# Windowed attention and a depthwise convolution: the order of small steps in each slot, and the last tail buffer

**Profiler page.** One profiled execution on the slowest core, in us unless ns is written; L12 is line 12 of the kernel. 1 busy time (PEld: TensorE's weight loads), 2 busy tenths in 40 slices (PEclk: granted clock), 3 DMA queues, 4 the chain that ended last, 5 costly groups with the idle time before them and its releaser, 6 DMA issues.

```text
span 947.3 us, 36946 instructions; the slowest of 8 cores (928.3 to 947.3 us)
## 1 busy us (share of the span) xinstructions
PE 900.0 (95%) x15846; PEld 734.6 (78%) x15846; DVE 777.6 (82%) x1261; ACT 722.3 (76%) x1350; POOL 678.3 (72%) x930
## 2 busy tenths in 40 slices
PE   5899999999999899999999999999999999999996
PEld 4778888887778787877878778888888778787863
DVE  3266566679998899989989899788898899889886
ACT  0576666679987898879977887778778799779664
POOL 0554544577878877888778777777768888787656
PEclk9899999999999999999999988888889999999998
DMA  7600003000130004000130004000000000000112
GB/s 160 205 3 3 3 2 105 2 7 26 36 114 31 17 29 131 30 27 21 40 110 31 17 29 128 23 21 26 20 29 30 18 30 29 19 31 26 38 52 104
DMA packets 18739, 42.73 MB, mean 45 GB/s; under 512 B 2960, under 2 KB 15760, under 8 KB 17680
## 3 DMA queue, kind: packets, MB, share of 16 engines
q1 hardware_dynamic: 18432, 40.11, 13.6%
q10 hardware_dynamic: 144, 0.26, 0.1%
HBM read 20.64 MB, written 19.73 MB: 43 GB/s over the span
## 4 chain that ended last, share of the span: by engine, by line
PE 46%; POOL 24%; DVE 11%; issue 10%; ACT 7%; DMA 2%; SPq 0%; POOLq 0%; DVEq 0%; ACTq 0%
PE psR L457 18%; PE psO L457 8%; POOL yt L1023 8%; PE psS L484 6%; POOL P L1001 5%; POOL sT L994 5%; PE psS L524 5%; DVE psC L1361 4%; PE psO L541 4%; PE psR L628 3%; POOL xts L1010 2%; ACT prod L843 2%; DMA Xm<-in_x 1%; ACT PT L784 1%; DVE sT L1239 1%
## 5 line engine op out<-in xcount | busy, mean ns | idle before, releaser
L1023 POOL TENSOR_TENSOR yt<-yt,prod 128x448 f32<-128x448 f32 (+1 forms) x232 | 243.0, 1052 | 29.2 <-ACT prod L843 7.4
L1361 DVE SCALAR_TENSOR_TENSOR psC<-x1m,weff,psC 128x392 f32<-128x392 f32 (+1 forms) x378 | 232.4, 615 | 12.6 <-ACT psC L804 10.0
L994 POOL TENSOR_TENSOR sT<-sT,mx 128x392 f32<-128x392 f32 x192 | 156.5, 843 | 115.2 <-DVE mx L1246 114.8
L1001 POOL TENSOR_TENSOR P<-P,rc 128x392 f32<-128x392 f32 x192 | 157.6, 850 | 69.2 <-DVE rc L1261 68.8
L457 PE MATMUL psR<-xn,wm 128*128 128x400 f32 x384 | 169.7, 524 | 5.1 <-ACT qm L750 4.0
L457 PE MATMUL psR<-wm,xn 128*128 128x192 f32 x512 | 140.8, 358 | 2.6 <-ACT km L753 1.6
L843 ACT ACTIVATE prod<-x1t,weff 128x448 f32<-128x448 f32 (+1 forms) x232 | 134.7, 629 | 2.4 <-POOL yt L1023 1.1
L1239 DVE TENSOR_TENSOR sT<-psS,BM 128x1176 f32<-128x1176 f32 x64 | 88.3, 1380 | 55.2 <-PE psS L484 55.0
L1254 DVE TENSOR_REDUCE sm<-P 128x24 f32<-128x1176 f32 x64 | 88.1, 1376 | 54.4 <-ACT P L775 53.0
L457 PE MATMUL psR<-xts,wth 128*128 128x400 f32 x192 | 130.0, 677 | 0.0
L457 PE MATMUL psO<-om,wm 128*128 128x392 f32 x256 | 116.0, 536 | 10.8 <-DVE ots L1268 10.5
(11 more groups left out here) (137 smaller groups left out, 1914.4 us busy)
## 6 DMA issues: line engine op xcount, KB each, us to landing
Xm<-in_x SPq DMA_DIRECT2D x7, 1568.0 KB, 8.4
out<-ym SPq DMA_DIRECT2D x48, 196.0 KB, 2.0
Xt<-in_x SPq DMA_DIRECT2D x16, 392.0 KB, 10.0
out<-yt SPq DMA_DIRECT2D x23, 224.0 KB, 2.3
out<-ym SPq DMA_DIRECT2D x10, 224.0 KB, 2.6
Xm<-in_x SPq DMA_DIRECT2D x4, 392.0 KB, 11.2
out<-yt SPq DMA_DIRECT2D x7, 140.0 KB, 1.8
out<-Xm SPq DMA_DIRECT2D x2, 252.0 KB, 2.3
```

The source lines that it names most:

```text
L994: TT(v, v, per_window(mx[:, u, :]), ALU.subtract).then_inc(centred, 1)
L1001: TT(v, v, per_window(rc[:, u, :]), ALU.mult).then_inc(probs, 1)
L1023: TT(acc, acc, product(q, i), ALU.add).then_inc(conv_p, 1)
L1361: v_.scalar_tensor_tensor(out=out, in0=v, scalar=weff[:, n % 2, 0, tap:tap + 1], in1=acc, op0=ALU.mult, op1=ALU.add).then_inc(conv_m, 1)
```

**Starting point.**

| what | us |
|---|---|
| time, median of 3 runs | 958.37 (943.76 to 968.41) |
| the profiled execution, its own time | 949.09 |
| its span on the slowest core, core 3 | 947.3 (clock 0.953) |
| span of core 0 | 928.3 (clock 0.984) |
| TensorE busy | 900.0 (95%) |
| VectorE busy | 777.6 (82%) |
| ScalarE busy | 722.3 (76%) |
| GpSimd busy | 678.3 (72%) |
| one tap of the main convolution on VectorE (mean of 378) | 0.615 |

**Task.**

```python
def _L0_conv_ref(x, qkv_w, qkv_b, proj_w, proj_b, rel_table):   # shifted 7x7 windows, 6 heads of 32
    xs = jnp.roll(x, (-SHIFT, -SHIFT), axis=(1, 2))
    ...
    qkv = (xw @ qkv_w + qkv_b).reshape(B, NW, L, 3, NH, HD)
    attn = jnp.einsum('bwihd,bwjhd->bwhij', q, k)
    attn = attn + bias[None, None] + mask[None, :, None]
    attn = jax.nn.softmax(attn, axis=-1)
    out = jnp.einsum('bwhij,bwjhd->bwihd', attn, v).reshape(B, NW, L, C)
    out = out @ proj_w + proj_b
    ...
def _L1_conv_ref(x, w, b):                                      # depthwise 3x3, SAME, 192 channels
    ...
# x is (64, 56, 56, 192) in float32; _gn is a group norm over 32 groups of 6 channels
x = x + _L0_conv_ref(_gn(x), ...)
x = x + _L1_conv_ref(_gn(x), ...)
```

**Change tried.** TensorE makes the first product (query) before the projection. VectorE does a tap ahead of each residual, moves the low half of the attended values (`o_lows`) forward in the third slot of an image and that slot's input statistics into the next one, and gathers the second norm's statistics at the end of its slot; the addition of the projection bias to the means goes from VectorE to GpSimd. GpSimd does its small arithmetic and the padding before it normalises the probabilities; in the slot that pads, the tail adds come last, and the copies of columns are made two slots earlier. The last tail step gets a buffer in Xm of its own. At the start, the tail loads of image 0 are issued by ScalarE, TensorE runs fewer warming matmuls (`keep_busy`), and the tail statistics are taken strip by strip. The core of the diff:

```diff
@@ -341,6 +341,12 @@
             base = (img - 1) % NX * XS + (9 * is_tail + tap) * 128
             return Xm[:, base:base + 128]
 
+        def tail_y(img, q):
+            if (img, q) == (IMAGES - 1, STEPS - 1):
+                base = (IMAGES - 1) % NX * XS + sum(j[3] for j in LATE) * WW
+                return Xm[:, base:base + tail_rows(q) * WW]
+            return yt[:, q % 2, 0:tail_rows(q) * WW]
+
         def piece_bank(p):
             return psC[:, 0, 0:PIECE_ROWS * WW] if p == PIECES - 1 else psS[:, p, 0:PIECE_ROWS * WW]
 
@@ -357,17 +363,14 @@
         @block.sync
         def _(sp):
 
-            half, pair = PIX // 2, 2 * TOK
+            pair = 2 * TOK
 
             def first_main(i):
                 sp.dma_start(Xm[:, i * pair:(i + 1) * pair], x[0, 0:128, i * pair:(i + 1) * pair]).then_inc(x_first[i], 16)
 
             first_main(0)
-            first_main(1)
-            for p0, c0 in ((0, 0), (64, half)):
-                sp.dma_start(Xt[p0:p0 + 64, 0:half], x[0, 128:192, c0:c0 + half]).then_inc(x_first_tail, 16)
-            first_main(2)
-            first_main(3)
+            for i in range(1, 4):
+                first_main(i)
             for dst, src in ((wf[0:64, :], wqkv[128:192, :]), (wf[64:128, :], wqkv[128:192, :]),
                              (wm[:, :], wqkv[0:128, :]), (vec[:, :], vecs), (cw[:, :, :], convw),
                              (b0[0:64, :, :], bias[0:64, 0:UNITS, :]), (b0[64:128, :, :], bias[64:128, UNITS:HEADS, :]),
@@ -426,7 +429,7 @@
                 else:
                     sp.wait_ge(conv_p, 8 * (made(IMAGES - 1, 2 * q) + 1))
                 sp.dma_start(y_tail[IMAGES - 1, :, q * TAIL_STEP * WW:(q * TAIL_STEP + tail_rows(q)) * WW],
-                             yt[:, q % 2, 0:tail_rows(q) * WW]).then_inc(stored_t[q % 2], 16)
+                             tail_y(IMAGES - 1, q)).then_inc(stored_t[q % 2], 16)
 
             for k in range(len(EARLY) + 1):
                 store_job(k)
@@ -634,7 +637,7 @@
                 e1, e2 = stage(n, r, LAG_PROJ + 1), stage(n, r, LAG_PROJ + 2)
                 if (n, r) == (-1, STRIPS - 1):
                     fold()
-                    keep_busy(4)
+                    keep_busy(3)
                 if (n, r) == (0, 0):
 
                     pe.wait_ge(w_low, 1)
@@ -649,11 +652,11 @@
                     scores(*s)
                 if (n, r) == (IMAGES, 1):
                     transpose_probs(*o)
+                if live(*b):
+                    qk(*b, 0)
                 if live(*e):
                     project(*e, 0)
                     project(*e, 1)
-                if live(*b):
-                    qk(*b, 0)
                 if live(*o) and (n, r) != (IMAGES, 1):
                     transpose_probs(*o)
                 if n == IMAGES and r in (0, 2):
@@ -668,8 +671,6 @@
                     convolve(4)
                 if closes(*a1):
                     averages(0, a1[0], 0, b)
-                    if a1[0] == 0:
-                        keep_busy(3)
                 if closes(*a2):
                     averages(0, a2[0], 1, b)
                 if live(*b):
@@ -694,6 +695,8 @@
         def _(act):
             A = nc.scalar.activation
             act.dma_start(G[:, :, :], gavg).then_inc(groups_loaded, 16)
+            for p0, c0 in ((0, 0), (64, PIX // 2)):
+                act.dma_start(Xt[p0:p0 + 64, 0:PIX // 2], x[0, 128:192, c0:c0 + PIX // 2]).then_inc(x_first_tail, 16)
 
             def split_weights():
                 act.wait_ge(consts, 16 * CONSTS)
@@ -830,10 +833,13 @@
                 if share == 0 and q == 0 and n == IMAGES - 1:
                     act.wait_ge(edges_tail, 7)
                 if share == 0:
-                    if g >= 2:
+                    if (n, q) == (IMAGES - 1, STEPS - 1):
+
+                        act.wait_ge(resid, 4 * ALL)
+                    elif g >= 2:
 
                         act.wait_ge(stored_t[q % 2], 16 * ((STEPS_DONE + q if n == IMAGES - 1 else g) // 2))
-                    A(yt[:, q % 2, 0:tail_rows(q) * WW].rearrange("p (a b) -> p a b", b=WW), shifted(TAPS[0]),
+                    A(tail_y(n, q).rearrange("p (a b) -> p a b", b=WW), shifted(TAPS[0]),
                       ACT.Identity, scale=weff[:, n % 2, 1, TAPS[0]:TAPS[0] + 1], bias=b2[:, n % 2, 1:2]).then_inc(prods, 1)
                 for i in (2 * share, 2 * share + 1):
 
@@ -1013,7 +1019,7 @@
             def add_products(n, r, share):
 
                 q, g = r // 2, made(n, r)
-                acc = yt[:, q % 2, 0:tail_rows(q) * WW]
+                acc = tail_y(n, q)
                 for i in (2 * share, 2 * share + 1):
 
                     pool.wait_ge(prods, 9 * g + i + 2)
@@ -1028,6 +1034,8 @@
             def second_moments(k, n):
 
                 pool.wait_ge(taken[k], upto(2, n, 1, IMAGES - 1))
+                if k:
+                    pool.wait_ge(gathered[1], upto(4, n, 4, IMAGES - 1))
                 TT(dv[:, k, :], mv[:, k, :, 0], avg[:, k, 0, :], ALU.add).then_inc(gn[k], 1)
                 after(k, n, 1)
                 TT(t2[:, k, :], dv[:, k, :], dv[:, k, :], ALU.mult).then_inc(gn[k], 1)
@@ -1085,6 +1093,17 @@
                 copy(x1tail(n, 64, 128, 30, 1, 0, XW), x1tail(n, 0, 64, 1, 1, 0, XW)).then_inc(fixed, 1)
                 fixes(12)
 
+            def columns(n):
+                copy = nc.gpsimd.tensor_copy
+                pool.wait_ge(resid, upto(4, gidx(n, STRIPS - 1), 4))
+                copy(x1main(n, 1, MAIN_ROWS - 2, 1, 3), x1main(n, 1, MAIN_ROWS - 2, 57, 3)).then_inc(fixed, 1)
+                copy(x1tail(n, 0, 128, 1, TAIL_ROWS - 2, 1, 3), x1tail(n, 0, 128, 1, TAIL_ROWS - 2, 57, 3)).then_inc(fixed, 1)
+
+            def means_with_bias(n):
+                pool.wait_ge(bias_ready, 3)
+                pool.wait_ge(gathered[1], upto(4, n, 3, IMAGES - 1))
+                TT(mv[:, 1, :, 0], mv[:, 1, :, 0], bp[:, :], ALU.add).then_inc(gathered[1], 1)
+
             def pads(n, part):
 
                 copy = nc.gpsimd.tensor_copy
@@ -1101,9 +1120,6 @@
                 if part:
                     return rows(n, R, C, fill, fixes, copy)
                 after(1, n, 11)
-                pool.wait_ge(resid, upto(4, gidx(n, STRIPS - 1), 4))
-                copy(x1main(n, 1, R - 2, 1, 3), x1main(n, 1, R - 2, 57, 3)).then_inc(fixed, 1)
-                copy(x1tail(n, 0, 128, 1, C - 2, 1, 3), x1tail(n, 0, 128, 1, C - 2, 57, 3)).then_inc(fixed, 1)
                 fixes(1)
                 fill(x1main(n, 0, R, 0, XW)[:, :, 0:58:57], R, 2, 0)
                 fixes(2)
@@ -1144,20 +1160,15 @@
                     centre(*s, 0)
                     centre(*s, 1)
                     centre(*s, 2)
+                if closes(*e1):
+                    means_with_bias(e1[0])
                 if tail_streamed(*c1):
                     add_products(*c1, c1[1] % 2 * 2 + 1)
-                if tail:
-                    add_products(*c, c[1] % 2 * 2 + 0)
                 if closes(*e3) and e3[0] < IMAGES - 1:
                     pads(e3[0], 0)
-                if live(*s):
-                    normalise(*s, 0)
-                    normalise(*s, 1)
-                    normalise(*s, 2)
-                if live(*m):
-                    if live(*s):
-                        pool.wait_ge(probs, upto(3, gidx(*s), 3))
-                    low_tail(*m)
+                    pads(e3[0], 1)
+                elif tail:
+                    add_products(*c, c[1] % 2 * 2 + 0)
                 if e1 == (IMAGES - 1, STRIPS - 1):
                     tail_columns()
                 if closes(*e1):
@@ -1168,8 +1179,18 @@
                     input_norm(a2[0])
                 if closes(*e2):
                     conv_weights(e2[0])
-                if closes(*e3) and e3[0] < IMAGES - 1:
-                    pads(e3[0], 1)
+                if live(*s):
+                    normalise(*s, 0)
+                    normalise(*s, 1)
+                    normalise(*s, 2)
+                if live(*m):
+                    if live(*s):
+                        pool.wait_ge(probs, upto(3, gidx(*s), 3))
+                    low_tail(*m)
+                if closes(*e1) and e1[0] < IMAGES - 1:
+                    columns(e1[0])
+                if closes(*e3) and e3[0] < IMAGES - 1 and tail:
+                    add_products(*c, c[1] % 2 * 2 + 0)
 
                 if (n, r) == (-1, STRIPS - 1):
                     tables()
@@ -1337,8 +1358,6 @@
                 else:
                     v_.bn_aggr(mv[:, 1, 0, :], st2[:, 0, 0:9, :]).then_inc(gathered[k], 1)
                     v_.bn_aggr(mv[:, 1, 1, :], st2[:, 1, 0:5, :]).then_inc(gathered[k], 1)
-                    dve.wait_ge(gathered[k], upto(4, n, 3, IMAGES - 1))
-                    v_.tensor_tensor(mv[:, 1, :, 0], mv[:, 1, :, 0], bp[:, :], ALU.add).then_inc(gathered[k], 1)
 
             def convolve(n, r, i):
 
@@ -1373,21 +1392,21 @@
                 if live(*s):
                     add_bias(*s)
                     maxima(*s)
```

(23 more changed lines are left out.)

**Outcome.** Slower: a run takes 3.5% more time than it did.

The changed kernel takes 982.5 us (median of 6 runs) against 958.9 for the kernel before in the same comparison: a ratio of 1.035, 95% interval 1.022 to 1.047. It is slower, where 945 us was forecast. The medians are over all runs, and every ratio is of the mean times of those runs in which no die stood long at a lower clock (976.1 us in three runs against 943.4 in two), so that it is not the quotient of the medians. The profiled execution's slowest core spans 979.6 us, core 3 of it 952.6, and the cores' mean clocks lie between 0.950 and 0.983.

What follows compares the result with a forecast made beforehand. TensorE was taken to set the pace of the steady slots with little slack. Gains of 9 (middle) + 3.5 (end) + 1 (start) = 13.5 us took 958.4 to 945 us, with 8 chances in 10 between 926 and 962.

Steps and rivals of the forecast that it cites:

- The query product covers the wait for the low half of the attended values: Full-clock slots under convolution: product ahead of the projection covers 3.4 us in 400 us; ScalarE, waiting 24.8 us, starts exponentials sooner.
- VectorE stays over 90% busy, so most waits only change owner; of the 22 us that TensorE idles under convolution at full clock 9 are gained: Full-clock slots under convolution, some 500 us: reordering gains 9 of 22 us of TensorE idle, a judgement.
- the whole budget: TensorE idle in full-clock slots under convolution: 500 x 0.045 = 22 us; faster by over 2% needs nearly all, chance 0.32.
- Throttled stretches gain nothing: Stretches granted 0.81 of the clock, roughly 560 to 700 us: TensorE does not idle, so better order gains nothing.
- The padding ahead of the tail adds shortens the wait of the first tap: GpSimd's padding ahead of the tail adds should shorten the first tap's wait, 10.7 us over four images.
- The end gives 3.5 us: Last tail step: with its own buffer, store wait 2.44, first tap 0.62 and product 0.43 us leave the chain: 3.5 us.
- The start gives 1 us: Start of the kernel: tail loads change queue and some warming matmuls go; 1 us allowed.
- The way to a slower kernel that the prediction named: Tap ahead of residual delays next attend: 0.6 us in some 56 slots, about 988 us; slower by over 2%: 0.09.

**Why the prediction was wrong.**

The main cause of the measured outcome is one statement. The first query product was moved ahead of the projection, and it reads the low half of the normalised tail (the rounding remainder that GpSimd makes of ScalarE's normalised values), which GpSimd writes almost last in its slot, behind the three products of probabilities and reciprocals. That closes a ring: product, projection, transposes, ScalarE's copy of them and its two exponentials behind it, VectorE's sums and reciprocals, GpSimd's probabilities and low half, and the next product. The ring takes 12.57 us in a slot without convolution, where TensorE's own work, without any idle time before the change, takes 12.07. In 59 of 63 slots of core 3 the product starts within 0.15 us of the end of the low half, under convolution too. The move alone, in the kernel before, gave a time of 1.035 of it; the changed kernel without the move took 0.973; and with the move kept but the low half made ahead of the probabilities it took 0.967. While the product is first, the rest of the change hardly shows: an image at full clock takes 108.5 us with the move alone and 108.6 with all of it.

- "The query product covers the wait for the low half of the attended values" was the step that failed. It did cover that wait, which left the list, but the prediction put the product's own wait at nothing: it took the product's inputs to be ready as soon as TensorE came to it, without a reason. The trace of before showed when they are: in a slot without convolution the low half ended at 122.69 us, while TensorE came free at 122.27, so whatever was put there and needed the low half would wait at least 0.4 us in every such slot. Core 3 of the changed kernel has 35.3 and 16.7 us of waits of TensorE ahead of that product, put down to ScalarE and to "issue"; in the changed kernel the move costs 6.2 us an image (108.6 against 102.4).
- "VectorE stays over 90% busy, so most waits only change owner; of the 22 us that TensorE idles under convolution at full clock 9 are gained" was mis-sized. An image at full clock went from 106.0 to 108.6 us. But without the product's move it went to 102.4, 3.6 us less, with VectorE 95% busy in place of 93% and TensorE 98.4%. Over six such images that is 22 us, the size of the whole budget, and the kernel took 917.8 us beside 943.6: a gain of over 2% was there.
- "Throttled stretches gain nothing" held: under convolution at a clock of 0.81 slots took 14.11 and 15.18 us before, and 14.11 and 15.19 with the whole change and the low half made earlier. The changed kernel had this clock in slots without convolution, which took 14.11 and 15.18 us with no idle time of TensorE (50.00 of 50 us busy), more than the 12.57 of the ring; whether it loses under convolution at this clock no run shows. The Trainium skill, "TensorE: Matmul & The Clock Gate", Part 1, tells of a current limiter that takes a whole die to 13/16 of the clock once three of its cores run dense matmuls; the traces show that level, 0.81, but on two cores of a die (2 and 3 in the kernel before, 159 us each, 6 and 7 in the changed one, 161 us each) while the others stayed at 1.00 or 0.50. A whole die was seen at it too, as the page has it: in an execution of the kernel with the product put back that took 1035.8 us, its four cores had mean clocks of 0.81 to 0.82. So here it came both ways; where it came by pairs the measurement differs from the page, and decides.
- "The padding ahead of the tail adds shortens the wait of the first tap" held. The 10.7 us are gone, and the slot that held the wait and the one after it fell from 14.60 and 13.96 to 13.71 and 12.92 us, and without the product's move to 12.95 and 12.56. No run moved the padding alone, so that it made these falls is argued.
- "The end gives 3.5 us" was mis-sized: 1.3 us on core 3. The wait of 2.44 us for the store left the chain, but ScalarE comes to the last tail step only after an eviction that waits for TensorE, and the first tap (0.52) and the product (0.43) still stood on the chain.
- "The start gives 1 us" was not seen. The first bias addition of VectorE starts at 37.3 us in the kernel before and 38.4 in the changed one, at the median of the cores, with up to 6.6 us between the cores of one kernel; 35.8 with the product moved alone, which keeps the old start, and 38.2 with the product put back, which has the new one. If anything the new start is a little later.
- The way to a slower kernel that the prediction named, a tap ahead of the residual that holds the next attended values, is not what happened: with the taps put back the changed kernel took 976.9 us, and an image the same 108.6.

The undisturbed slots do not give the whole of the difference. On core 0 five images of the steady part took 530.6 us before and 553.0 after, 22.4 more, and five times the 2.5 us of an undisturbed image are 12.6. The other 9.8 fall almost wholly in images with a short stretch at half clock. This is how one looks, in windows of core 3 of the changed kernel (stretch, its length; busy us and instructions of TensorE, its weight loads, VectorE, ScalarE and GpSimd; clock, DMA share, GB/s):

```profile
350.00:360.00 10.00, 9.88 (x143) 8.07 (x143) 9.38 (x15) 7.93 (x15) 7.12 (x9) 1.00 0.07 23
360.00:370.00 10.00, 8.82 (x127) 6.77 (x125) 7.92 (x15) 6.69 (x14) 7.88 (x10) 0.83 0.06 23
370.00:380.00 10.00, 9.15 (x224) 7.47 (x222) 8.21 (x16) 9.59 (x18) 5.70 (x7) 1.00 0.91 258
```

The mean clock of 0.83 in the middle line is a part of it at 0.50, TensorE is idle in more than a tenth of it, and the slot from the image's second strip to its third, which holds it, took 15.99 us in place of 14.37. Between 60 and 880 us such stretches add up, at the median of the cores, to 27 us in the changed kernel and 39 with the product moved alone, 17 in the kernel before, 10 with the low half made earlier and 7 with the product put back. That they come with TensorE's waits is seen in the order of these numbers, but no run held the clock apart from the waits, so how much of the loss they make by themselves is argued, not shown.

**What to carry to other kernels.**

Before a step is moved forward in an engine's list, take from the trace when each of its inputs is ready in the slot, not only what it would cover: a step with 1.7 us of slack behind another of 2 us has none in front of it. Where the profile names a releaser, check it against the semaphores that the step waits on; here a wait on ScalarE and GpSimd was put down to ScalarE, which had long been done. When two orders look like a trade, look for the input that can be made earlier: here the low half cost nothing ahead of GpSimd's own wait.

**What the runs showed that was not expected.**

- TensorE spent more time at half clock where it waited a little in every slot: 0.50 of full speed for 27 to 39 us, at the median of the cores, between 60 and 880 us (10 to 51 on single cores), against 7 to 10 us where it hardly waited. On core 3 of the changed kernel three such stretches came with no wait of TensorE over 1.8 us after the start.
- With the product first, TensorE also stopped once or twice in the middle of the scores, for 2.0 to 5.5 us: on four of the eight cores of the changed kernel, on seven with the product moved alone, on four and five with the product first and the taps or the small steps put back, on none of the kernel before, nor with the product put back, nor with the low half earlier. It came in the slot in which the next image is loaded. Two windows of core 3 of the kernel with the product moved alone (columns as above):

```profile
490.00:495.00 5.00, 3.06 (x88) 2.71 (x87) 4.13 (x8) 4.92 (x11) 3.35 (x4) 1.00 0.96 257
495.00:500.00 5.00, 1.98 (x23) 1.56 (x22) 0.87 (x1) 1.11 (x2) 0.05 (x1) 0.70 0.58 143
```

  The DMA engines are 96% busy, TensorE stops for 5.0 us, which the waits of this stretch put down to "issue", and the clock falls. The busier of the core's two queues of instruction packets starts none from 479 to 495 us, where it mostly starts one every 3 to 12 us. That would fit a late arrival of instructions behind the load, but gaps of up to 14 us in this queue stand on other cores without a stop, and no run held the load back; the cause stays open.
- The slots of different cores and images at full clock agree to 0.03 us in most places, so that a change of 0.5 us in a slot could be read from a single execution while the times of whole runs spread by 1 to 2%.
